# Ending the decoder tile by tile: own sums and norms, free banks for the last projections, a later bias add

## What was changed

In the last head group's unit 7, VectorE takes the statistics and moments of tile 0, the projection sum of tile 1 and its statistics, ahead of that unit's `output_low`. Behind the group each tile has its own sum, statistics and norm. The projections of tiles 2 and 3 go to banks 5 and 6 (bank 7 and bank 5 before), and `experts_in` to banks 7 and 6 (6 and 7 before). TensorE's order of transposes, `experts_in` and base products is another, and the last base product is split in halves around `transpose_weighted(1)`. Pool waits for the first pair's expert weights (`hw_ready` of 2) before it does the low part of `lb` and the four bias adds. The last sum is written into `xs`, not `yb`, and the last norms are per tile, those of tiles 0 and 1 behind the statistics of both.

```diff
--- before.py
+++ after.py
@@ -632,6 +632,7 @@
             pool.tensor_tensor(ral[:], raraw[:], rah[:].bitcast(F32), ALU.subtract).then_inc(f_split, 1)
             for t in range(T):
                 ln_power(4 * T + t)
+            pool.wait_ge(hw_ready, 2)
             pool.wait_ge(f_high, C + 2)
             pool.tensor_tensor(lbl[:], lbraw[:], lbh[:].bitcast(F32), ALU.subtract).then_inc(f_split, 1)
             pool.wait_ge(d_bb, 16)
@@ -1445,6 +1446,11 @@
             query_rows(3, 1)
             query_low(3, 3)
 
+            def added_stats(t):
+                dve.wait_ge(o_added, T * (G - 1) + t + 1)
+                mark(t, dve.bn_stats(stat[:, t, 0:6], xr[:, t, :]))
+                row_moments(t)
+
             def dve_group(g, more):
                 first = isinstance(g, int) and g == 0
                 for u in range(8):
@@ -1481,29 +1487,27 @@
                         scores_max(g, u + 2, SPARE * (u % 2))
                     if more and u >= 4:
                         query_low(g * T + T + u - 4, u - 4)
+                    if not more and u == 7:
+                        added_stats(0)
+                        add_projection(g * T + 1, 1)
+                        added_stats(1)
 
             dve_group(0, True)
             with dve.Fori(1, G - 1) as g:
                 dve_group(g, True)
             dve_group(G - 1, False)
             output_low(G - 1, 7)
-            for pair in PAIRS_OF_TILES:
-                for t in pair:
-                    if t == T - 1:
-                        xt_low_parts(5 * T)
-                        xt_low_parts(5 * T + 1)
-                    if t:
-                        add_projection(T * (G - 1) + t, t, SPARE if t == T - 1 else 7)
-                for t in pair:
-                    dve.wait_ge(o_added, T * (G - 1) + t + 1)
-                    mark(t, dve.bn_stats(stat[:, t, 0:6], xr[:, t, :]))
-                for t in pair:
-                    until(t)
-                    mark(t, dve.bn_aggr(stat[:, t, 6:8], stat[:, t, 0:6]))
-                for t in pair:
-                    until(t)
-                    dve.tensor_scalar(stat[:, t, 8:9], stat[:, t, 7:8], LN_EPS, None, ALU.add).then_inc(moments, 1)
-                normalise(pair, 4, lambda t: xr[:, t, :])
+            row_norm(4 * T)
+            row_norm(4 * T + 1)
+            add_projection(T * (G - 1) + 2, 2, SPARE)
+            added_stats(2)
+            xt_low_parts(5 * T)
+            xt_low_parts(5 * T + 1)
+            row_norm(4 * T + 2)
+            add_projection(T * (G - 1) + 3, 3, SPARE + 1)
+            added_stats(3)
+            row_norm(4 * T + 3)
+            xt_low_parts(5 * T + 2)
 
             dve.wait_ge(d_br, 16)
 
@@ -1511,7 +1515,7 @@
 
                 pair = PAIRS_OF_TILES[n]
                 z = [zt[:, k, pair[0]:pair[0] + 2, :] for k in range(8)]
-                to = bank[6 + n][:, 0:2 * RA].rearrange("p (t m) -> p t m", m=RA)
+                to = bank[7 - n][:, 0:2 * RA].rearrange("p (t m) -> p t m", m=RA)
                 both = [P, 2, NE]
                 counts = cst[:, K_CNT:K_CNT + NE].unsqueeze(1).broadcast_to(both)
                 dve.wait_ge(ra_done, 2 * n + 2)
@@ -1547,23 +1551,32 @@
                 dve.tensor_tensor(htl[:, 2 * n:2 * n + 2, :], bank[n][:, 0:2 * P].rearrange("p (t q) -> p t q", q=P),
                                   hth[:, 2 * n:2 * n + 2, :].bitcast(F32), ALU.subtract).then_inc(hw_split, 1)
 
-            def last_norm(pair):
-                for t in pair:
-                    dve.wait_ge(ff_done, t + 1)
-                    dve.wait_ge(xs_ready, t + 1)
-                    row_free(t, 5)
-                    mark(t, dve.tensor_tensor(yrow(t), bank[2 + t][:], xs[:, t, :], ALU.add))
-                moments_of(pair, 5, yrow)
-                normalise(pair, 5, yrow)
+            def last_stats(t):
+                dve.wait_ge(ff_done, t + 1)
+                dve.wait_ge(xs_ready, t + 1)
+                mark(t, dve.tensor_tensor(xs[:, t, :], bank[2 + t][:], xs[:, t, :], ALU.add))
+                until(t)
+                mark(t, dve.bn_stats(stat[:, t, 0:6], xs[:, t, :]))
+                row_moments(t)
+
+            def last_norm(t):
+                dve.wait_ge(rstd, 5 * T + t + 1)
+                dve.tensor_scalar(xr[:, t, :], xs[:, t, :], stat[:, t, 6:7], stat[:, t, 9:10], ALU.subtract, ALU.mult)\
+                    .then_inc(ln_done, 1)
 
             experts(0)
-            xt_low_parts(5 * T + 2)
             xt_low_parts(5 * T + 3)
             experts_low(0)
             experts(1)
-            last_norm(PAIRS_OF_TILES[0])
+            last_stats(0)
             experts_low(1)
-            last_norm(PAIRS_OF_TILES[1])
+            last_stats(1)
+            last_norm(0)
+            last_norm(1)
+            last_stats(2)
+            last_stats(3)
+            last_norm(2)
+            last_norm(3)
 
 
         @block.tensor
@@ -1965,23 +1978,24 @@
             with pe.Fori(1, G - 1) as g:
                 pe_group(g, True)
             pe_group(G - 1, False)
-            project(T * (G - 1) + 2, 2, G - 1)
-            pe.wait_ge(s_max, 16 * G)
+            project(T * (G - 1) + 2, 2, G - 1, SPARE)
             pe.wait_ge(p_low, 16 * G)
             pe.wait_ge(a_low, 8 * G)
             transpose_ln(5, 0, 4)
             transpose_ln(5, 1, 4)
-            project(T * (G - 1) + 3, 3, G - 1, SPARE)
+            project(T * (G - 1) + 3, 3, G - 1, SPARE + 1)
 
 
             def experts_in(t):
 
                 pe.wait_ge(f_split, C + 1)
                 pe.wait_ge(xt_ready, 5 * T + t + 1)
-                tile_gemm(bank[6 + t // 2][:, t % 2 * RA:(t % 2 + 1) * RA], t, rah, ral).then_inc(ra_done, 1)
-
-            def base_product(t):
-                for c in range(C):
+                if t % 2 == 0:
+                    pe.wait_ge(o_added, T * (G - 1) + t + 2)
+                tile_gemm(bank[7 - t // 2][:, t % 2 * RA:(t % 2 + 1) * RA], t, rah, ral).then_inc(ra_done, 1)
+
+            def base_product(t, chunks=range(C)):
+                for c in chunks:
                     s = slice(t * P, (t + 1) * P)
                     product(bank[2 + t][:], xth[:, c, s], xtl[:, c, s], wbh[:, c], wbl[:, c], c == 0, False)
 
@@ -1999,19 +2013,19 @@
                     product(bank[2 + t][:], hth[:, t, :], htl[:, t, :], lbh[:], lbl[:], False, True).then_inc(ff_done, 1)
 
             experts_in(0)
+            transpose_ln(5, 2, 4)
             experts_in(1)
-            transpose_ln(5, 2, 4)
+            base_product(0)
             transpose_ln(5, 3, 4)
-            base_product(0)
-            pe.wait_ge(o_added, T * G)
             experts_in(2)
+            base_product(1)
             experts_in(3)
             transpose_weighted(0)
-            base_product(1)
+            base_product(2)
             experts_out(0)
-            base_product(2)
+            base_product(3, (0, 1))
             transpose_weighted(1)
-            base_product(3)
+            base_product(3, (2, 3))
             experts_out(1)
 
 
```

## The program it belongs to

```python
x = _layernorm(x + xattn(x, ctx, ...))       # 32 heads, out @ o_proj_w.T
base_out = jnp.einsum('bsd,od->bso', x, W_base) + b_base
logits = jnp.einsum('bsd,ed->bse', x, W_router) + b_router
weights = sparsemax(logits)                  # 8 experts
h = jnp.einsum('bsd,edr->bser', x, lora_A)   # rank 16
expert_out = jnp.einsum('bser,bse,ero->bso', h, weights, lora_B)
x = _layernorm(x + base_out + expert_out)
```

## Where the time went without the edit

| | before |
|---|---|
| median of 3 runs | 826.06 us (825.86 to 826.25) |
| profiled execution, its own time | 826.11 us |
| span in the profile | 824.3 us |
| mean granted clock of TensorE | 0.957 |
| busy share: TensorE matmul, VectorE, ScalarE, Pool | 91%, 76%, 59%, 40% |

### One profiled run, no edit

The page is one execution under the profiler, slowest core; times in us unless marked ns, Lnnn a source line. Parts: engine busy times, 40 slices in busy tenths (PEclk is TensorE's granted clock), DMA queues, the critical chain, the costliest instruction groups (busy, mean ns, idle before and its releaser), DMA issues.

```text
span 824.3 us, 14850 instructions
## 1 busy us (share of the span) xinstructions
PE 750.3 (91%) x4574; PEld 613.1 (74%) x4575; DVE 629.0 (76%) x1642; ACT 483.2 (59%) x1091; POOL 330.7 (40%) x322
## 2 busy tenths in 40 slices
PE   4885979999999978879999999999999999998876
PEld 2353867777777756658888888888888888887765
DVE  3779438888888874777978978879788787888665
ACT  2752327777777853367656666566666666656410
POOL 0166755455445432524423434245224441413331
PEclk9887989999999988889999999999999999999978
DMA  8620200000000120111101110111011101020001
GB/s 309 242 103 8 108 1 9 6 15 13 13 13 13 52 90 1 52 52 52 33 20 52 51 51 0 51 51 51 2 49 51 51 0 51 9 94 27 14 0 52
DMA packets 21828, 39.36 MB, mean 48 GB/s; under 512 B 1760, under 2 KB 6368, under 8 KB 21792
## 3 DMA queue, kind: packets, MB, share of 16 engines
q1 hardware_dynamic: 21792, 38.91, 13.8%
HBM read 37.86 MB, written 1.05 MB: 47 GB/s over the span
## 4 chain that ended last, share of the span: by engine, by line
PE 64%; DVE 17%; ACT 9%; issue 7%; DMA 1%; POOL 1%; DVEq 0%; SPq 0%; POOLq 0%; ACTq 0%
PE bank L1579 16%; PE bank L1581 16%; PE bank L1580 16%; PE bank L1901 6%; ACT rowp L799 2%; DVE ptl L1419 2%; PE bank L1602 1%; PE bank L1729 1%; DVE rowp L1305 1%; PE bank L1739 1%; ACT wqh L873 1%; PE bank L1872 1%; DMA xr<-in_x 1%; ACT px L911 1%; PE bank L1754 1%
## 5 line engine op out<-in xcount | busy, mean ns | idle before, releaser
L911 ACT ACTIVATE px<-px,small 128x512 f32<-128x512 f32 x128 | 91.5, 716 | 122.0 <-DVE small L1404 122.0
L1419 DVE TENSOR_TENSOR ptl<-bank,pth 128x512 fp32r<-128x512 f32 x128 | 82.3, 683 | 8.1 <-ACT pth L917 7.0
L578 POOL TENSOR_TENSOR wol<-stg,woh 128x512 fp32r<-128x512 f32 x32 | 40.5, 1299 | 117.9 <-ACT woh L879 117.9
L1404 DVE CUSTOM_DVE_ANT_0 px<-bank,mk 128x512 f32<-128x512 f32 x128 | 82.8, 682 | 0.9 <-PE bank L1581 0.9
L593 POOL TENSOR_TENSOR small<-small,half 128x4 f32<-128x4 f32 x32 | 36.1, 1129 | 110.8 <-DVE small L1384 110.7
L1579 PE MATMUL bank<-ptl,vh 128*128 128x256 f32 x256 | 74.8, 292 | 3.4 <-issue 1.9
L799 ACT ACTIVATE rowp<-rowp,nrm 128x128 f32<-128x128 f32 (+1 forms) x128 | 57.1, 447 | 34.9 <-DVE nrm L1305 34.2
L1901 PE MATMUL bank<-cst,px 128*128 128x128 f32 x512 | 70.3, 278 | 2.2 <-DVE px L1413 2.1
L1580 PE MATMUL bank<-pth,vl 128*128 128x256 f32 x256 | 72.2, 282 | 0.0
L1581 PE MATMUL bank<-pth,vh 128*128 128x256 f32 x256 | 72.2, 282 | 0.0
L917 ACT ACTIVATE pth<-bank 128x512 fp32r<-128x512 f32 x128 | 69.5, 597 | 2.3 <-PE bank L1901 1.4
(11 more groups left out here) (259 smaller groups left out, 2220.6 us busy)
## 6 DMA issues: line engine op xcount, KB each, us to landing
stg<-in_wqT SPq DMA_DIRECT2D x8, 1024.0 KB, 5.5
stg<-in_woT SPq DMA_DIRECT2D x8, 1024.0 KB, 5.3
waraw<-in_waT SPq DMA_DIRECT2D x1, 3072.0 KB, 15.4
ctxn<-in_ctx SPq DMA_DIRECT2D x2, 1024.0 KB, 13.2
ctr<-in_ctxT SPq DMA_DIRECT2D x8, 256.0 KB, 2.7
wkraw<-in_wkT SPq DMA_DIRECT2D x1, 2048.0 KB, 7.7
wvraw<-in_wvT SPq DMA_DIRECT2D x1, 2048.0 KB, 8.0
m<-in_m0T SPq DMA_DIRECT2D x1, 1024.0 KB, 5.4
```

Source lines behind the costliest of these rows:

```text
L578: pool.tensor_tensor(wol[:, j, :], stg[:, j, :], woh[:, j, :].bitcast(F32), ALU.subtract)\
L911: act.activation(px[k][:], px[k][:], ACT.Exp, scale=-1.0, bias=xmx[:, k:k + 1], accum_out=xz[:, k:k + 1]).then_inc(s_exp, 1)
L1404: dve.tensor_tensor_reduce(px[k][:], bank[at_bank + q][:], mk[:, q, :], -1.0, 3e38, ALU.add, ALU.min, xmx[:, k:k + 1]).then_inc(s_max, 1)
L1419: dve.tensor_tensor(ptl[:, :, cols], bank[2 + q][:].rearrange("p (k q) -> p k q", q=P), pth[:, :, cols].bitcast(F32), ALU.subtract).then_i ...
```

## Measured

Run time went down by 1.3%.

| | before | after |
|---|---|---|
| median | 826.15 us (825.86 to 826.66, 4 runs) | 815.57 us (813.82 to 817.39, 4 runs) |
| ratio after to before | | 0.9874, 95% interval 0.9849 to 0.9899 |
| profiled execution, its own time | 826.11 us | 817.39 us |
| span in its profile | 824.3 us | 815.6 us |
| mean granted clock of TensorE | 0.957 | 0.967 |

The kernel is 10.6 us faster. Executions differ by a few microseconds in the hundreds of microseconds ahead of the changed stage (it starts between 770.2 and 774.3 us in the eight traces here), so the traces are compared from one point that all kernels have: the start of TensorE's last transposes of probabilities (772.62 us before, 773.57 us after). From there to the end of the span it was 824.3 - 772.62 = 51.7 us and is now 815.6 - 773.57 = 42.0 us, 9.7 us less. Its length is read from one trace of each kernel.

What follows compares the result with a forecast made beforehand. From 778 us a chain between TensorE and VectorE was taken to bound the kernel; TensorE ending about 11 us earlier, less a tail of 6.2 us instead of 4.0, gave net about 9 us: 817.0 us, range 814.3 to 820.5.

Steps and rivals of the forecast that it cites:

- the arithmetic is slow because of Pool: First expert call behind the last head group: 7.2 us against the second's 3.4, only because Pool adds the bias simultaneously.
- the 5.9 us of idle time: TensorE's idle time in the windows between 778 and 817.8 us; some 5 us of it expected to go.
- all of the slow clock's cost: TensorE's matmuls after idle stretches, at granted clock 0.79, 0.51 and 0.56: about 5.5 us lost, all expected to go.
- TensorE ends about 11 us earlier: End of TensorE's work: about 11 us sooner, from some 5 us of idle and all 5.5 us of slow clock.
- the tail would cost about 2.2 us: Finishing four tiles one after the other: VectorE ends about 6.2 us behind TensorE instead of 4.0.
- The rival: TensorE's clock stays lower through the whole new stretch: some 20 us of matmuls take 40, near 837 us; slower 0.03.

## Afterwards

### Why the prediction was right

The forecast was 817.0 us within 814.3 to 820.5; measured were 815.57 us. The main cause of the measured gain is that TensorE no longer runs dry behind the last head group. It ran dry chiefly because Pool's four bias adds (5.2 us) ran beside the first call of VectorE's expert arithmetic, in which three small steps took 1.2 us each instead of 0.17 and the whole call 7.2 us instead of 3.4; and after the gaps TensorE ran at half its clock. One line, Pool's wait for the first pair's expert weights, put alone into the kernel before, brings 8.6 of the 9.7 us that the stage from the last transposes of probabilities to the end became shorter (51.7 to 43.1 us, the whole change 42.0). The stages are read from one trace of each kernel; by the medians that line alone brings 8.0 us and the whole change 10.6.

- That the arithmetic is slow because of Pool: right. With the whole change the first call of the expert arithmetic takes 3.4 us, and its `tensor_scalar` step that took 1.20 us before takes 0.17; with Pool's wait taken out of the changed kernel that step takes 1.20 us again. Pool's low part of the weights `lb`, just ahead of the adds, cost something too, which the forecast does not name: VectorE's norms of tiles 2 and 3 took 1.99 us beside it, and 1.16 with Pool's wait put alone into the kernel before.
- That about 5 of the 5.9 us of idle time and all of the slow clock's cost would go, so that TensorE ends about 11 us earlier: right. From the start of the stage TensorE's end moved from 45.2 to 33.4 us, 11.8 us. Its idle time fell from 6.0 to 1.0 us, 5.1 less. The same 186 matmuls kept it busy for 39.1 us before and 32.4 us after, 6.7 less, somewhat more than the 5.5 that the forecast had for the slow clock. The clock is 1.00 in all stretches with TensorE at work, where it was 0.79, 0.51 and 0.56. The one wait left is 0.98 us, where the projection of tile 2 had waited 1.62 us: the free bank let it start sooner, but not at once, since its operand's low part is done only 0.1 us before it starts.
- That the slow clock's 5.5 us and the idle time can be added up: only because both went. In the kernel before with its gaps filled by matmuls whose result nobody reads, every wait kept, the clock stayed at 1.00 and the stage was only 4.4 us shorter. The 5.5 us count every slow matmul, also those of the base product from 791 to 794.6 us, about 7 x (0.43 - 0.23) = 1.4 us. TensorE had to wait behind that product anyway, so as long as that wait ends no sooner, these 1.4 us only turn into waiting; 5.5 - 1.4 = 4.1 us is close to what was measured.
- That the tail would cost about 2.2 us: right. VectorE ends 6.2 us behind TensorE instead of 4.0, as forecast, and the span ends 8.6 us behind TensorE's last matmul instead of 6.5. But finishing tile by tile is no loss in the traces. With the old paired norms put back into the changed kernel the tail is 6.6 us, TensorE ends 2.2 us later, since its last products then wait 1.91 us for VectorE, and the stage is 42.1 us all the same. So of the 11.8 us by which TensorE ends earlier, some 2 bring nothing.
- What the forecast did not say is that the parts of the change do the same work twice. All but Pool's wait brings 7.9 us of the stage, Pool's wait alone 8.6, both 9.7 (by the medians 6.1, 8.0 and 10.6). TensorE's new order, with base products between the expert products, brings 2.9 us of the stage when Pool's adds come early, and nothing when they come late.
- The rival, that TensorE stays at the lower clock throughout (837 us), did not come about: no gap behind the first late projection is left.

### What to carry to other kernels

When small steps on VectorE suddenly take as long as one of Pool's instructions, look at what Pool does at that time, and move that work behind a semaphore of the chain that matters: one wait was worth nearly as much as the whole rearrangement. Price a gap on TensorE together with the slower matmuls behind it, but leave out slow matmuls that are followed by a wait which stays: what they lose is taken off that wait. Matmuls without use, put into the gaps, separate the price of the clock from that of the waits.

### What the runs showed of the hardware

- Pool's operations on SBUF tensors (a 128x512 add took 1.3 us) hold up only some of VectorE's steps. Beside them, in the changed kernel without Pool's wait, an operation of two SBUF tensors of 16 elements took 1.25 us, a `tensor_scalar` from SBUF to SBUF 1.20 us (both 0.16 to 0.17 without Pool), and the 512-element norm 1.50 us instead of 0.54; an add with one input in PSUM took 0.16 us and `max` 0.24 for two, as without Pool. The Trainium skill, page "SBUF — State Buffer", section "SBUF: two separate sides", says that GpSimd and VectorE share one pair of ports, held for a whole instruction, and that VectorE needs it in a two-port mode or with two SBUF inputs; this case's traces agree (1.25 and 1.20 us against 0.16 and 0.24); that the `tensor_scalar` ran in a two-port mode is not to be seen in them.
- TensorE's clock fell to 1.2 GHz, half of its upper level of 2.4, at 791 us of the kernel before, after gaps of 0.82 and 0.79 us, so ahead of the gap of 2.81 us (matmuls of 512 columns then came every 0.43 us instead of 0.23). From 788.6 us to 791.5 us TensorE had done nothing but twice four transposes, each four behind one of those gaps. With Pool's wait put alone into that kernel the clock stayed at the upper level through gaps of 1.62, 0.82 and 0.63 us, and in the changed kernel without Pool's wait through one of 1.46. Which of the gaps decides was not tried.
- Filling the gaps with useless matmuls made the kernel 4 us faster (821.9 us beside 825.93), though every wait of before stayed.
